# Attention over sorted edges: a group's transposes ahead of its products, and the carry difference on GpSimd and ScalarE

### Which function is being tuned?

```python
w_m = (efeat @ W_msg + b_msg).reshape(E, 16, 16)
w_a = (efeat @ W_attn + b_attn).reshape(E, 16, 16)
h_src = feat[src][:, :, None]
e1, e2 = w_m * h_src, w_a * h_src
seg_max = segment_max(e2, dst)
ex = exp(e2 - seg_max[dst])
attn = ex / segment_sum(ex, dst)[dst]
ft = segment_sum(e1 * attn, dst).sum(axis=1)
```

### What was edited?

TensorE makes all four transposes of a group before its four products. The masks are copied in two parts, the one for the maxima at the start of ScalarE's group, the one for the sums at its end. VectorE no longer computes `egap`: its last segment maximum signals, GpSimd subtracts, and ScalarE adds the mask as the bias of the exponential. VectorE takes up the products one at a time, and the order of its sums, maxima and differences is changed.

```diff
 # GpSimd
                     if not first:
                         pool.wait_ge(a_tr[s], j * G)
-                        pool.wait_ge(a_gap[s], j)
                     nc.gpsimd.tensor_tensor(z[:, s]...)
+                def fall(j, s):
+                    pool.wait_ge(a_gap[s], j + 1)
+                    nc.gpsimd.tensor_tensor(egap, amax[:, 1 - s, G - 1, :], smax[:, 0, :], ALU.subtract).then_inc(a_fall[s], 1)
                 with pool.Fori(1, AHALF - 1) as j:
                     for s in range(2):
+                        fall(j - 1, s)
                         outer(j, s, False)
                         fetch(j + 1, s, False)
 # ScalarE
                 if piece:
-                    nc.scalar.activation(egap, egap, ACT.Exp).then_inc(a_exp[s], 1)
-            def masks(j, s):
-                nc.scalar.activation(aring[:, s], resets[:, :, bass.ds((2 * j + s) * G, G)], ACT.Copy).then_inc(a_ring[s], 1)
+                    act.wait_ge(a_fall[s], j + 1)
+                    nc.scalar.activation(egap, egap, ACT.Exp, bias=aring[:, s, 0, 0:1]).then_inc(a_exp[s], 1)
+            def maxima_mask(j, s):
+                nc.scalar.activation(aring[:, s, 0], neg[:, bass.ds((2 * j + s) * G, G)], ACT.Copy).then_inc(a_ring[s], 1)
+            def sums_mask(j, s):
+                nc.scalar.activation(aring[:, s, 1], keep[:, bass.ds((2 * j + s) * G, G)], ACT.Copy).then_inc(a_keep[s], 1)
-            def group(j, s):
+            def group(j, s, again):
                 b, jb = 1 - s, j - 1 + s
+                if again:
+                    act.wait_ge(a_exp[s], j * NEXP)
+                maxima_mask(j, s)
                 for k in range(G):
                     if k == G - 1:
                         weights(jb, b, 0)
                     turned(j, s, k)
-                masks(j, s)
                 weights(jb, b, 1)
+                sums_mask(j, s)
 # TensorE
             def group(j, s, first):
-                turn(j, s, 0, first)
-                for k in range(1, G):
+                for k in range(G):
                     turn(j, s, k, first)
-                    product(j, s, k - 1)
-                product(j, s, G - 1)
+                for k in range(G):
+                    product(j, s, k)
 # VectorE
+                def first_maximum(s):
+                    v.scalar_tensor_tensor(smax[:, 0, :], smax[:, 1, :], aring[:, s, 0, 1:2], amax[:, s, 0, :],
+                                           ALU.add, ALU.max).then_inc(a_gap[s], 1)
-                def gap(s):
-                    return v.scalar_tensor_tensor(egap, amax[:, 1 - s, G - 1, :], aring[:, s, 0, 0:1], smax[:, 0, :],
-                                                  ALU.add, ALU.subtract).then_inc(a_gap[s], 1)
                     weighted(jb, b, 0)
                     dve.wait_ge(a_ring[s], j + 1)
+                    products(j, s, 1)
+                    m = running_max(s, 0)
                     products(j, s, HG)
-                    m = running_max(s, 0)
                     need(m)
                     m = running_max(s, 1)
                     weighted(jb, b, 1)
-                    products(j, s, G)
+                    products(j, s, HG + 1)
                     need(m)
                     m = running_max(s, 2)
+                    products(j, s, G)
                     if again:
                         dve.wait_ge(a_sum[s], j * G)
                     r = rescaled(jb, b)
...
                     running_sum(jb, b, 0)
+                    dve.wait_ge(a_keep[b], jb + 1)
                     need(m)
                     m = segment_max(s, 2)
                     running_sum(jb, b, 1)
                     differences(s, 3, 4)
+                    running_sum(jb, b, 2)
                     need(m)
                     m = segment_max(s, 1)
-                    running_sum(jb, b, 2)
+                    running_sum(jb, b, 3)
+                    dve.wait_ge(a_top, 16 * (2 * j + s))
                     need(m)
                     differences(s, 2, 3).then_inc(a_d[s], 1)
-                    dve.wait_ge(a_top, 16 * (2 * j + s))
-                    m = segment_max(s, 0)
-                    running_sum(jb, b, 3)
-                    need(m)
-                    gap(s)
-                    differences(s, 0, 2).then_inc(a_d[s], 1)
+                    first_maximum(s)
+                    differences(s, 1, 2)
+                    dve.wait_ge(a_gap[s], j + 1)
+                    differences(s, 0, 1).then_inc(a_d[s], 1)
```

More of the change, by code:

```diff
@@ L295, in gnn_program @@
         a_gap = ring("a_gap")
+        a_fall = ring("a_fall")
         a_ring = ring("a_ring")
+        a_keep = ring("a_keep")
         a_put = ring("a_put")
@@ L516, in attention @@
                 for s in range(2):
+                    fall(AHALF - 2, s)
                     outer(AHALF - 1, s, False)
+                for s in range(2):
+                    fall(AHALF - 1, s)
                 for s in range(2):
@@ L684, in group @@
                     turned(j, s, k)
-                masks(j, s)
                 weights(jb, b, 1)
+                sums_mask(j, s)
+            maxima_mask(0, 0)
             for k in range(G):
                 turned(0, 0, k)
-            masks(0, 0)
-            group(0, 1)
+            sums_mask(0, 0)
+            group(0, 1, False)
             with act.Fori(1, AHALF) as j:
                 for s in range(2):
-                    group(j, s)
+                    group(j, s, True)
             for piece in range(2):
@@ L1219, in attention @@
                 differences(0, 3, 4)
-                for k in range(G - 2, -1, -1):
+                for k in range(G - 2, 0, -1):
                     need(segment_max(0, k))
+                first_maximum(0)
                 differences(0, 2, 3).then_inc(a_d[0], 1)
-                gap(0)
+                dve.wait_ge(a_gap[0], 1)
                 differences(0, 0, 2).then_inc(a_d[0], 1)
@@ L1239, in attention @@
                 dve.wait_ge(a_w[1], 2 * AHALF)
+                dve.wait_ge(a_keep[1], AHALF)
                 for k in range(G):
```

### What does the profiler show before the change?

One profiled execution on the slowest core, in us unless ns is written; L12 is line 12 of the kernel. 1 busy time (PEld: TensorE's weight loads), 2 busy tenths in 40 slices (PEclk: granted clock), 3 DMA queues, 4 the chain that ended last, 5 costly groups with the idle time before them and its releaser, 6 DMA issues.

```text
span 8948.2 us, 249505 instructions
## 1 busy us (share of the span) xinstructions
PE 7047.8 (79%) x98927; PEld 6790.9 (76%) x98927; DVE 7179.2 (80%) x14062; ACT 1833.4 (20%) x4253; POOL 5036.1 (56%) x4569
## 2 busy tenths in 40 slices
PE   6999947777777777777777735999959999599995
PEld 6999936666666666666666635999959999599995
DVE  7999848888888888888888866888847777477774
ACT  0000024444444444444444431000000000000000
POOL 3666655555555555555555555555545555455554
PEclk9999968777777777787877767999979999799997
DMA  2322213444444434444344432111111111111110
GB/s 93 90 91 88 74 53 120 121 122 123 123 123 121 123 120 123 123 123 123 120 121 122 123 107 59 48 48 48 48 28 48 48 48 48 28 48 48 48 48 24
DMA packets 794677, 758.23 MB, mean 85 GB/s; under 512 B 210208, under 2 KB 754784, under 8 KB 794560
## 3 DMA queue, kind: packets, MB, share of 16 engines
q1 hardware_dynamic: 649088, 668.17, 23.0%
q0 software_dynamic: 140528, 86.77, 5.6%
q10 hardware_dynamic: 5008, 2.59, 0.1%
HBM read 240.60 MB, written 519.73 MB: 85 GB/s over the span
## 4 chain that ended last, share of the span: by engine, by line
PE 59%; DVE 24%; issue 8%; POOL 4%; ACT 3%; DMA 1%; DVEq 1%; ACTq 0%; SPq 0%; POOLq 0%
PE ps L760 37%; PE ps L811 13%; PE ps L804 9%; DVE amax_room L1139 5%; DVE flat L1171 3%; DVE flat L875 2%; POOL got L441 2%; DVE msg L1045 2%; DVE spare L1144 2%; DVE run L1066 2%; DVE stt L875 2%; DVE wide_buf L1029 1%; DVE raw L875 1%; DVE flat L1029 1%; DVE junk L1072 1%
## 5 line engine op out<-in xcount | busy, mean ns | idle before, releaser
L441 POOL DMA_INDIRECT msg<-feat,cidx x1680 | 1728.0, 1029 | 1510.3 <-PE ps L760 1135.0
L441 POOL DMA_INDIRECT hsrc<-feat,aidx x1568 | 1538.5, 981 | 1624.3 <-DMA aidx<-src_sorted 1233.1
L760 PE MATMUL ps<-parts,wide_buf 128*128 128x112 bf16 x42336 | 2107.7, 213 | 271.1 <-DVE wide_buf L1029 269.6
L760 PEld LDWEIGHTS ps<-parts,wide_buf 128*128 128x128 bf16 x42336 | 2093.7, 98 | 276.7 <-issue 271.6
L804 PE MATMUL ps<-idm,z_room 128*102 128x128 f32 x4704 | 1120.9, 364 | 1268.3 <-DVE flat L875 1020.3
L760 PE MATMUL ps<-parts,flat 128*128 128x112 bf16 x42336 | 2100.1, 213 | 7.2 <-DVE flat L1029 7.2
L760 PEld LDWEIGHTS ps<-parts,flat 128*128 128x128 bf16 x42336 | 2086.2, 98 | 10.7 <-DVE flat L1029 10.7
L811 PE MATMUL ps<-wsb,zT 102*128 102x192 f32 (+1 forms) x9408 | 2048.8, 373 | 1.6 <-ACT zT L665 1.6
L811 PEld LDWEIGHTS ps<-wsb,zT 102*128 102x128 f32 x9408 | 1974.6, 245 | 6.4 <-ACT zT L665 2.4
L804 PEld LDWEIGHTS ps<-idm,z_room 128*102 128x102 f32 x4704 | 683.8, 169 | 1505.0 <-issue 612.6
L665 ACT ACTIVATE zT<-ps 102x384 f32<-102x384 f32 x1568 | 771.6, 492 | 2334.1 <-PE ps L804 2333.9
(11 more groups left out here) (210 smaller groups left out, 4268.6 us busy)
## 6 DMA issues: line engine op xcount, KB each, us to landing
state_tab<-flat SPq DMA_DIRECT2D x784, 512.0 KB, 3.9
raw<-quot_tab SPq DMA_DIRECT2D x224, 576.0 KB
run_tab<-run SPq DMA_DIRECT2D x224, 224.0 KB, 2.0
top_tab<-spare SPq DMA_DIRECT2D x392, 128.0 KB, 3.6
msg<-feat,cidx POOLq DMA_INDIRECT x1680
hsrc<-feat,aidx POOLq DMA_INDIRECT x1568, 2.3
efs<-in_ef SPq DMA_DIRECT2D x392, 34.0 KB, 1.9
msg<-in_x,cidx POOLq DMA_INDIRECT x560
```

The source lines that it names most:

```text
L441: return pool.indirect_dma_start(dest, None, table, rows_at(idx))
L760: last = nc.tensor.matmul(block[:, 0:QW].rearrange("p (q c) -> p q c", c=D), hot[s][:, m, t * P:(t + 1) * P], parts[:, m * Q:(m + 1) * Q, ...
```

### What were the times without the change?

| what | value |
|---|---|
| median of three runs | 8,950.99 us |
| profiled execution, its time and its span | 8,950.01 us, 8,948.2 us |
| mean granted TensorE clock of the span | 0.869 of full speed |
| busy, whole span: PE, VectorE, ScalarE, GpSimd | 79%, 80%, 20%, 56% |
| share of PE on the chain that ended last | 59% |
| one product (six matmuls) at half and at full clock | 1.91 and 1.04 us |
| three transposes of one column at half and at full clock | 0.84 to 0.88 and 0.54 us |
| running maximum, segment maximum, gap on VectorE | 476, 476 to 479, 480 ns |
| first running sum, each later one | 680, 742 ns |
| ScalarE: copy of a transposed column, mask copy, exp of egap | 492, 202, 411 ns |

### Did it help?

The edit cost 3.8% of the run time.

The changed kernel takes 9,286.15 us (median of 8 runs, 9,282.81 to 9,287.74) against 8,949.71 us before (8 runs): ratio 1.0375, 95% interval 1.0364 to 1.0386. That is 336 us more, or 0.86 us for each of the 392 attention groups. The forecast was 8,985 us with a range to 9,140 us: slower, as forecast, but by ten times as much, and outside the range.

A forecast was written before the change was run, and what follows sets the result against it. GpSimd's loop was to bound attention: its floor rises from 9.6 to about 10.1 us, giving 10.3 us a group, 0.1 us more, x 392, about +35 us on 8,951: 8,985 us, range 8,870 to 9,140 us.

The forecast's parts named there:

- GpSimd's gets worse: GpSimd's attention loop: the subtraction adds about 0.5 us a group, raising its floor from 9.6 to about 10.1 us.
- a late subtraction holds up the rescaling: Attention group: GpSimd's subtraction can now start late and delay VectorE's rescaling; no separate size given.
- The subtraction itself: On GpSimd, by elements 256/1088 of the 2.07 us product: about 0.5 us a group.
- The forecast's floor of 9.6 us before: GpSimd's loop before the change: gathers, product, index wait and gaps can't close under about 9.6 us a group.
- the shortest wait for the indices: GpSimd's loop before the change: shortest index wait of the stretch taken as 2.68 us, against 3.14 us otherwise.
- TensorE's loop gets somewhat better on average: TensorE and VectorE's loop: 9.0 us for 8.8 at full clock, about 10.3 for 11.1 us from half clock.
- The wait to the first product: TensorE's group at full clock: 3.5 us, as the first product waits for the fourth running sum.
- The products: TensorE's four products of a group at full clock: 4 x 1.0 us.
- a group from half clock: TensorE's group starting at half clock: about 10.3 us in place of 11.1 us, if the clock returns as early.
- The stretch behind the last product: VectorE has one running maximum and the first running sum left: about 1.4 us to the next transpose, from about 2.4.
- The forecast's strongest rival: Clock stays up through evenly spread transposes, groups close at GpSimd's 10.05 us floor, kernel 8,890 us; faster side 0.36.
- its group of 11.1 us: Kernel before: TensorE and VectorE's loop said to close in 11.1 us where TensorE starts a group at half clock.

### Why was the prediction right on the side and wrong on the size and the cause?

**Main cause.** The transposes-first order together with a rescaling that VectorE starts only after the last product makes one chain out of everything: four running sums (3.73 us), then all four products, much of them at half clock (5.51 us), then rescaling, one maximum and one sum (1.86 us), 11.10 us a group against 10.23 us before. With TensorE's old alternation alone put back the kernel took 8,995.5 us instead of 9,286.2; with the rescaling alone moved ahead of the wait for the fourth product it took 9,000.9 us. So either half of the pair, undone, removes 285 to 291 of the 336 us. The transposes-first order on the kernel before, alone, cost 889 us.

**"GpSimd's gets worse", and that is why the kernel gets slower: the step that failed first.** The forecast had the subtraction lengthen GpSimd's loop of gathers and product until that loop set the pace. The floor is real: where the other loop is short, GpSimd has almost no slack and groups close at 10.2 to 10.4 us, and the subtraction then costs 46 to 49 us in the kernel, not far from the 35 us that was forecast for the whole change. But in the changed kernel it bound nothing. With the difference back on VectorE and everything else as in the change, the time was 9,286.5 us, the same. So the side came right by luck: the kernel got slower for another reason than the one forecast. The forecast also feared that a late subtraction holds up the rescaling. In the changed kernel the rescaling took 0.69 us as before; with the alternation back it took 1.05 us on average, held up by GpSimd's product rather than by a late carry (it waited 6 us in 2,000 for ScalarE's exponential of it). The subtraction itself was mis-sized, 0.73 us for 0.5 us: scaling by elements left out a part that does not shrink with them (2.06 us for 1,088 elements, 0.73 us for 256). The forecast's floor of 9.6 us before also took 2.68 us for the shortest wait for the indices. The stretch has shorter ones, and GpSimd's products there start as little as 9.47 us apart:

```profile
3012.45 0.99 POOL L441 DMA_INDIRECT hsrc<-feat,aidx  x1 [2.60 <-DMA aidx<-src_sorted]
```

The Trainium skill, GPSIMD Engine Reference, section 3.1 on elementwise cycle accounting, says that a two-input operation there takes about twice as long as on VectorE and that GpSimd pays two dispatch hops in software for an instruction where VectorE pays one. Here VectorE's one operation, which also added the mask, took 480 ns, and GpSimd's 727 ns: the trace agrees in direction, but the factor is 1.5.

**"TensorE's loop gets somewhat better on average": wrong, and this is the step that missed the size.** It was the loop that set the time, and it got 0.87 us longer. Term by term:

- The wait to the first product, forecast as 3.5 us at full clock, was 3.73 us: nearly right.
- The products, forecast 4 x 1.0 us at full clock, took 5.51 us on average and never under 4.89 us. For a group from half clock the forecast was about 10.3 us in all, if the clock came back as early as before. In the trace the fourth transposes of every group seen ran at half clock (0.88 us for 0.54): the clock dropped during the four transposes, which start about 1 us apart, with idle time of 0.45 to 0.52 us between them at full clock and 0.17 us once it has dropped, and the granted clock of the stretch fell from 0.79 to 0.73. The groups then took 10.4 to 12.2 us. No group there had all its products at full clock, which take 3.66 us; before, with products between the transposes, whole groups at full clock did occur and closed in 8.8 us.
- The stretch behind the last product, forecast 1.4 to 1.5 us, was 1.86 us. The forecast counted one maximum and one sum and took the rescaling for done; in the diff it still stands behind the wait for the fourth product, as it did before. With it moved ahead, the median of this stretch was 1.39 us.

The loop at full clock was forecast well; the clock was not. An estimate from these rows: 3.38 us to the first product in a group at full clock, 3.66 us of products and 1.86 us behind them make 8.90 us, where the forecast had 9.0 us and the kernel before shows 8.81 us. Measured are 11.10 and 10.23 us, so half clock takes about 2.2 us of a group, from 1.4 us before, and that difference is 0.8 of the 0.87 us. The forecast's strongest rival, a clock that stays up through the evenly spread transposes, is the opposite of what came.

The kernel before was also read wrongly in one place: its group of 11.1 us did not start at half clock. Its first transposes took 0.54 us, and the clock had dropped by the second, behind a wait of half a microsecond:

```profile
3003.07 0.88 PE L804 MATMUL ps<-idm,z_room 128*102 128x128 f32 x3 [0.52 <-DVE flat L1171]
```

With the rescaling moved, the products got 0.5 us shorter, and groups with all products at full clock appeared (3.66 us): most of what that edit gave back came through the clock. The Trainium skill says in TensorE: Matmul & The Clock Gate, section "Loop structure matters more than you think", that the loop nest decides whether the matmuls stay warm. The traces agree: 0.68, 0.73 and 0.80 of full clock for three kernels with the same matmuls (transposes first on the kernel before, the whole change, the whole change with the rescaling moved).

**The size.** 11.10 us a group in place of the forecast 10.3 us; 0.8 us x 392 is 314 us, about the miss (9,286 against 8,985 us). The gain expected from the masks and from the shorter way behind the last product did come (that stretch fell from 2.62 to 1.86 us, and VectorE's new order and the split masks are worth 553 us once transposes come first), but it did not pay for the 2.2 us that the first product starts later.

**What stays open.** Three kernels take 8,950 to 8,952 us, 10.24 us a group: the one before; the one with the alternation, VectorE's new order and the carry difference on VectorE; and the one with transposes first, early rescaling and the carry difference on VectorE. The starts of GpSimd's products in them scatter between 9.4 and 12.3 us apart. GpSimd is not their common floor: in the two new ones it waits, about 0.5 us a group, and closes in 9.4 us at times. TensorE's shortest groups in the kernel before, 8.8 us, are set by VectorE as well, which in the one looked at has no idle time in the 8.9 us from one first running sum to the next. That the rise and fall of TensorE's clock pulls the three to one mean pace is only argued. That the clock takes 1.85 of the 5.51 us of products is read from the same instructions at full clock, as TensorE has no idle time ahead of them; what makes it fall was not separated by a run, as extra TensorE work in the gaps was not tried. How much of the 46 to 49 us is GpSimd's floor and how much the collision of its product with the rescaling (below) was not separated either.

### What carries over to other kernels?

When work is moved ahead in one engine, write down the whole loop that it closes: how many releases the first dependent step now waits for, and what still stands behind the last one. In an in-order engine an operation that needs no product should not stand behind the wait for one; with the transposes first that placement cost 285 us. It was taken over from the kernel before, so a new order also has to be checked for what it leaves in place. Price short work with gaps in front of a dense block also at the clock that it leaves to the block (here 5.51 us for 3.66 us of products). The operation moved to GpSimd cost nothing while the other loop was longer, and 46 to 49 us once GpSimd's own loop had no slack.

### What did the runs show of the hardware that was not expected?

With VectorE's rescaling moved ahead of its wait for the fourth product, TensorE's idle time behind the products fell by about half a microsecond in the median (1.86 to 1.39 us), and the products themselves got as much shorter (5.51 to 5.01 us on average), by the granted clock (0.73 to 0.80). And three kernels with different orders agreed in time to 0.03% while the starts of their GpSimd products lay from 9.4 to over 11.4 us apart.

VectorE's rescaling, which reads both its operands from SBUF, was held up by GpSimd's product wherever the two met. In the kernel with the alternation and the subtraction on GpSimd it took 1,050 ns on average (159 of 193 met the product, and each ended 0.55 to 0.57 us after it); with the subtraction taken off GpSimd as well, two met it and the mean was 692 ns:

```profile
L890 DVE TENSOR_TENSOR stt<-flat,spare 128x512 f32<-128x512 f32 x196 | 135.6, 692 | 0.0
```

So work moved to GpSimd can also slow VectorE, by shifting GpSimd's other operations onto VectorE's; what that costs the kernel was not separated.
